# Outer products of the second half block moved to the tiles GH and GL, with VectorE's order changed for GL and the decayed C

**Trace summary.** The page is one execution under the profiler, slowest core; times in us unless marked ns, Lnnn a source line. Parts: engine busy times, 40 slices in busy tenths (PEclk is TensorE's granted clock), DMA queues, the critical chain, the costliest instruction groups (busy, mean ns, idle before and its releaser), DMA issues. The chain is left out here.

```text
span 1226.5 us, 22366 instructions
## 1 busy us (share of the span) xinstructions
PE 1053.3 (86%) x7476; PEld 927.3 (76%) x7476; DVE 897.0 (73%) x2370; ACT 582.9 (48%) x1325; POOL 356.1 (29%) x258
## 2 busy tenths in 40 slices
PE   5799999999999999999999999999998563596840
PEld 4788888898989888888888888888897453474520
DVE  7786969696969686968787787878696658485530
ACT  5644545454545454545455455454553223284530
POOL 2312121212130303030303030312213014777763
PEclk9899999999999999999999999999999685598775
DMA  8000110110110101010101020201010201499875
GB/s 260 35 2 35 36 35 36 36 36 35 36 36 36 52 19 53 19 65 6 65 7 70 1 70 2 69 18 53 1 53 1 98 34 35 126 220 198 163 100 65
DMA packets 42911, 70.98 MB, mean 58 GB/s; under 512 B 7866, under 2 KB 14778, under 8 KB 42786
## 3 DMA queue, kind: packets, MB, share of 16 engines
q1 hardware_dynamic: 33490, 48.17, 11.7%
q0 software_dynamic: 9312, 21.44, 9.4%
HBM read 42.20 MB, written 28.44 MB: 58 GB/s over the span
## 5 line engine op out<-in xcount | busy, mean ns | idle before, releaser
L384 PE MATMUL bank<-uL,WH 128*128 128x256 f32 x1088 | 323.2, 297 | 6.6 <-ACT XC L695 5.5
L384 PE MATMUL bank<-uH,WL 128*128 128x256 f32 x1088 | 308.5, 284 | 0.0
L384 PE MATMUL bank<-uH,WH 128*128 128x256 f32 x1088 | 307.9, 283 | 0.0
L384 PEld LDWEIGHTS bank<-uL,WH 128*128 128x128 f32 x1088 | 206.9, 190 | 21.4 <-ACT XC L695 7.2
L384 PEld LDWEIGHTS bank<-uH,WL 128*128 128x128 f32 x1088 | 207.4, 191 | 1.4
L384 PEld LDWEIGHTS bank<-uH,WH 128*128 128x128 f32 x1088 | 207.1, 190 | 0.0
L994 DVE SCALAR_TENSOR_TENSOR XC<-RAW,CW,XC 128x256 f32<-128x256 f32 x384 | 169.4, 510 | 0.0
L353 POOL TENSOR_TENSOR XC<-XC 128x512 f32<-128x512 f32 x48 | 62.1, 1295 | 219.6 <-ACT XC L742 218.1
L687 ACT COPY RAW<-bank 128x256 f32<-128x256 f32 x144 | 54.0, 375 | 149.2 <-DVE XC L994 102.6
L565 PE MATMUL bank<-OL,GH 128*128 128x512 f32 x256 | 104.2, 407 | 15.9 <-DVE GL L1125 15.9
L344 POOL COPY S<-SN 128x512 f32<-128x512 f32 x16 | 10.0, 625 | 360.3 <-PE bank L542 360.3
(11 more groups left out here) (227 smaller groups left out, 2225.8 us busy)
## 6 DMA issues: line engine op xcount, KB each, us to landing
U<-u SPq DMA_DIRECT2D x16, 512.0 KB, 3.7
X<-u SPq DMA_DIRECT2D x16, 512.0 KB, 3.8
out<-X SPq DMA_DIRECT2D x16, 512.0 KB, 2.8
normed<-XN SPq DMA_DIRECT2D x16, 512.0 KB, 2.8
W<-w SPq DMA_DIRECT2D x12, 256.0 KB, 3.8
W<-w SPq DMA_DIRECT2D x24, 128.0 KB, 4.2
XC<-w_in SPq DMA_DIRECT2D x2, 512.0 KB, 5.7
XD<-w_in SPq DMA_DIRECT2D x2, 512.0 KB, 7.4
```

The costliest lines, as they stand in the source:

```text
L384: mm = nc.tensor.matmul(out, w[:, c, wcols], x[:, c, ucols], start=k == 0, stop=k == 3 * DC - 1)
```

**Old kernel.**

| | before |
|---|---|
| median of 3 runs | 1226.91 us |
| profiled execution | 1228.33 us |
| its span | 1226.5 us |
| TensorE matmul busy | 1053.3 us (86%) |
| VectorE busy | 897.0 us (73%) |
| ScalarE busy | 582.9 us (48%) |
| GpSimd busy | 356.1 us (29%) |
| mean granted TensorE clock | 0.927 |

**Task.**

```python
zxbcdt = u @ W_in.T                       # u: layer norm of x
dt = softplus(dt + dt_bias)
xBC = silu(conv1d(xBC) + b_conv)          # 4 taps, per channel
A_dt = -exp(A_log) * dt                   # 8 heads
Lmat = exp(segsum(A_dt))                  # per head, lower triangle
Y_diag = einsum('bclhn,bcshn,bhcls,bcshp->bclhp', C, B, Lmat, x * dt)
states = einsum('bclhn,bhcl,bclhp->bchpn', B, decay_states, x * dt)
Y_off  = einsum('bclhn,bchpn,bhcl->bclhp', C, carried_states, exp(cumsum(A_dt)))
g = (Y_diag + Y_off + x * D) * silu(z)
out = x + (g * rsqrt(mean(g * g) + EPS) * norm_w) @ W_out.T
```

**Patch.** Four moves. GpSimd writes the products in parts of 4 heads; for q = 0 they go to AH and AL as before, for q = 1 to GH[half] and GL[half], and the wait before them is on the output projection of the block before (`p_out`) and no longer on the segment sums of q = 0. VectorE does `c_decay` (the decayed C, and ECE for `seg` and `carry`) right after `soft_a`, ahead of the second norm's statistics. VectorE does `low_part` 1 (GL for `project` 1) ahead of `soft_b`. TensorE does `gate_turn` behind piece 5 and `gates` behind the segment sums of q = 1.

```diff
-        def terms(n, q):
-
-            if last(n) and q == 1:
-                return [flat(x).rearrange("p (h l) -> p h l", h=HEADS) for x in (uH, uL)]
-            return AH[:, :, :], AL[:, :, :]
+        def terms(q, half):
+
+            if q == 1:
+                return [flat(x[half]).rearrange("p (h l) -> p h l", h=4) for x in (GH, GL)]
+            return [x[:, half * 4:half * 4 + 4, :] for x in (AH, AL)]
...
-                    if last(n) and q == 1:
-                        pool.wait_ge(p_piece, BLOCKS * NC)
-                    elif not (known(n) and n == 0 and q == 0):
-                        pool.wait_ge(p_seg, (n * Q + q) * 2)
-                    for part, src in zip(terms(n, q), (A1H[b], A1L[b])):
-                        pool.tensor_tensor(
...
+                    at(pool, (p_seg, p_out)[q], n * 4)
+                    for half in range(2):
+                        for part, src in zip(terms(q, half), (A1H[b], A1L[b])):
+                            pool.tensor_tensor(
...
-                pe.wait_ge(g_a, n * 2 * Q + 2 * q + 2)
+                pe.wait_ge(g_a, n * 8 + 2 * s + 2)
...
                 if back:
                     states(m, 0)
+                pieces(5)
                 if end and front:
                     gate_turn(n - 2)
-                pieces(5)
-                if end and front:
-                    gates(n - 2)
                 if back:
                     states(m, 1)
                     seg(m, 2)
                     seg(m, 3)
+                if end and front:
+                    gates(n - 2)
...
                 if front:
                     soft_a(n, b)
+                if back:
+                    c_decay(m, c)
                 if end and front:
                     norm2_stats(n - 2)
                     norm2_moments(n - 2)
...
                     norm1(n + 1)
-                if back:
-                    c_decay(m, c)
...
+                if back:
+                    low_part(m, c, 1)
                 if front and back:
                     soft_b(n, b)
-                if back:
-                    low_part(m, c, 1)
```

More of the change, by code:

```diff
@@ L329, in step @@
                 for q in range(Q):
-                    if last(n) and q == 1:
-                        pool.wait_ge(p_piece, BLOCKS * NC)
-                    elif not (known(n) and n == 0 and q == 0):
-                        pool.wait_ge(p_seg, (n * Q + q) * 2)
-                    for part, src in zip(terms(n, q), (A1H[b], A1L[b])):
-                        pool.tensor_tensor(
-                            part,
-                            src[:, q * HEADS:(q + 1) * HEADS].bitcast(F32).rearrange("p (h o) -> p h o", o=1).to_broadcast([P, HEADS, P]),
-                            up.rearrange("p (o l) -> p o l", o=1).to_broadcast([P, HEADS, P]), ALU.mult).then_inc(g_a, 1)
+                    at(pool, (p_seg, p_out)[q], n * 4)
+                    for half in range(2):
+                        for part, src in zip(terms(q, half), (A1H[b], A1L[b])):
+                            pool.tensor_tensor(
+                                part,
+                                src[:, q * HEADS + half * 4:q * HEADS + half * 4 + 4].bitcast(F32).rearrange("p (h o) -> p h o", o=1).to_broadcast([P, 4, P]),
+                                up.rearrange("p (o l) -> p o l", o=1).to_broadcast([P, 4, P]), ALU.mult).then_inc(g_a, 1)
             def keep(n, b):
@@ L501, in seg @@
                     pe.wait_ge(v_m, n * 4 + s - 1)
-                high, low = (x[:, half * 4:half * 4 + 4, :].rearrange("p h l -> p (h l)") for x in terms(n, q))
+                high, low = (x.rearrange("p h l -> p (h l)") for x in terms(q, half))
                 nc.tensor.matmul(LB[half][:, :], lowR[:, :], high, start=True, stop=False)
@@ L973, in soft_b @@
                 tap(n, 12)
-                at(dve, g_a, (n - 1) * 2 * Q)
+                at(dve, g_a, (n - 1) * 8)
                 nc.vector.tensor_copy(A1H[b][:, :], A1[b][:, :]).then_inc(v_dt, 1)
```

**Estimate beforehand.** The prediction took TensorE to bound the kernel: 1226.9 us, less 15 for GL and 7 for ECE, plus 8 for GpSimd's products delaying BD, gave 1213 us, range 1199 to 1229.

**After the run.** The kernel now needs 0.57% more time.

The changed kernel takes 1234.03 us (median of 6 runs, 1231.8 to 1236.99), the kernel before 1227.12 us in the same comparison (1225.71 to 1229.62). The ratio is 1.0057 with a 95% interval of 1.0037 to 1.0076: slower by some 7 us, where 14 us less had been forecast.

The account below looks back on a forecast made before the run.

Parts of the forecast that it names:

- GL, 15 us to be gained by moving `low_part` 1 ahead of `soft_b`: TensorE's wait of about 1 us per step ahead of the second output projection, 15.9 us in all, goes nearly whole: 15 us.
- ECE, its wait gone by moving `c_decay` and some 0.5 us of each step kept at BD: TensorE's 15.2 us wait ahead of the first segment sum goes; its states matmuls then wait for BD, keeping 7 us in all.
- The sum: The forecast's arithmetic for the whole kernel: 1226.9 - 15 - 7 + 8 = 1213 us.
- GpSimd's products, 0.6 us of delay per step and 8 us in all: Products of q = 1, now on top of VectorE's chain to ECE and BD, likeliest delay BD by 0.6 us per step.
- The collision itself: Products of q = 1, about 415.5 to 419.5 us, fall on VectorE's chain from the first norm factor to ECE and BD.
- the bound that was given beside it, 1.7 us: Limit on BD's delay: how much later VectorE's chain would end if it waited for GpSimd's last product.
- The slow case named beforehand: Small operations and products hold each other up; BD 2.4 us later in 14 steps, 34 us against 22 gained: about 1239 us.
- The gates' move, priced at nothing: Moving the gates was said only to change their place on TensorE; no term in the sum.

**Why the prediction was wrong.**

The main cause of the slowdown: GpSimd's outer products of the second half block, moved from behind VectorE's short chains to right behind the products of the first, hold VectorE's small dependent operations up, each for nearly a whole product. With these products left out and every new order kept, the kernel took 1205.5 us (ratio to before 0.9825), against 1234.0 us (1.0057) with them: they cost 28 us where they now stand. With the products' change alone in the kernel before it took 1247.6 us (1.0143), some 18 us more than before.

**GL, 15 us to be gained by moving `low_part` 1 ahead of `soft_b`: right in kind, slightly too large.** The wait went from 15.9 to 0.9 us. With this one move alone in the kernel before the time fell by 12 us (ratio 0.990); TensorE's wait for XD (x times dt), grown from 1.9 to 6.8 us, took back a part of the gain.

**ECE, its wait gone by moving `c_decay` and some 0.5 us of each step kept at BD: the sizes held, the place did not.** The wait fell from 15.2 to 1.6 us. What TensorE kept is 0.45 us per step, 0.29 us ahead of projection piece 4 and only 0.16 us at BD (2.7 us in all); both stops are there with and without the products of the second half block, and gone with c_decay put back. The larger one goes through ScalarE, whose root for the second norm now waits 1.69 us for VectorE's moments and stands ahead of the evacuation (its copy out of PSUM) for that piece. With c_decay put back in the changed kernel a step was 0.49 us longer (60.71 against 60.22), some 7 us over 14 steps; the medians, 1238.7 and 1234.0 us from separate comparisons, have intervals that overlap. The sum took off 7 us, the part kept, where 15.2 - 7 leaves 8; that slip is 1 us.

**GpSimd's products, 0.6 us of delay per step and 8 us in all: this step failed, in size and in who pays.** The collision itself was foreseen. The delay of BD was set at a third of the bound that was given beside it, 1.7 us, and measured 2.0 us, above the bound. Three more operations of the chain took 0.95 to 0.97 us where they had taken 0.16 or 0.17, the one ahead of them 0.60 in place of 1.30, and ECP and BD both ended 2.0 us later in the step. In place of 8 us the products cost some 18 us in the old orders, and 28 us in the new ones against none at all. The rows before the change pointed this way: the two small operations seen beside a product there had both ended with it (1.30 us for 2 columns, 1.82 for 3). In a chain each operation starts only when the last has ended, by then the next product is under way, and so each pays a product. Whether operations that don't need each other would be spared was not tried.

The payer was sought at BD. It sat earlier: TensorE stopped 0.68 us in each step at the broadcast of ECP (the exp of the summed A_dt), and 1.19 us ahead of projection piece 3, through ScalarE, whose exp for dt waits for VectorE's `soft_a` behind the same chain and stands in its fixed order ahead of the evacuation that frees the bank. Over the span the wait for ECP rose from 6.7 to 15.0 us and that for the evacuated pieces (XC) from 5.5 to 23.9; with the products left out they were 3.5 and 10.3. That path was in the code and not in the sum. The slow case named beforehand, small operations and products holding each other up beyond the bound, BD 2.4 us later in each step, 34 us lost and 22 gained, came within 5 us of the measured time and near the measured 2.0 us. But only one side was held up, as the products kept their 1.04 us each, and TensorE did not pay at BD.

The Trainium skill says, in "SBUF — State Buffer", section "SBUF: two separate sides", that VectorE and GpSimd share a pair of ports as "an exclusive lock, not a bandwidth split", taken for a whole instruction by whichever starts first, and that on VectorE's side this concerns operations in a 2-port mode, or with two SBUF inputs while the GpSimd operation reads SBUF. By that rule, the trace agrees: operations on 2 columns in SBUF ended with the product beside them (416.47 against 416.45), and one with PSUM as its source took 1.41 us with and without a product. That it is this lock and not another link between the two engines no run here shows.

**Not the orders.** The moves of the gates, of `c_decay` and of `low_part` are all in the kernel of 1205.5 us, which is 22 us faster than before. The gates' move, priced at nothing, was not timed alone. Nor is it that the products now share GH and GL with the gated output: VectorE's and ScalarE's waits ahead of writing these tiles, 57.9 and 18.1 us, are the same with the products left out. The products found no free place in the two later positions tried either: held back until TensorE had read the first half block's for its segment sums, they met the second norm's factor (0.93 to 0.96 us in place of 0.16 or 0.17), TensorE waited 38.8 us for BD, and the kernel took 1263.4 us; held back until VectorE had written BD (the decayed B), they met the convolution of B and C (three taps in 3.04 us in place of 1.53), TensorE waited 17.4 us for `mix` of the first half block, which frees its bank, and it took 1244.2 us. Both times also hold stretches at half the TensorE clock, below.

**What to carry to other kernels.**

Before GpSimd's work is moved, list what VectorE does in the new place: here a wide operation that reads PSUM was not touched (1.41 us with and without a product), while each link of a chain of tiny dependent operations in SBUF paid up to one GpSimd operation (0.95 to 0.97 us in place of 0.16 or 0.17). Then follow the late result on every engine with a fixed order, since the one that pays may be a third engine's instruction that stands behind a small wait. A transfer of work that shortens no wait is best timed alone: here `low_part`'s move alone gained 12 us and the products' move alone lost some 18, and each of the two could have been kept or dropped by itself.

**What the runs showed of the hardware.**

In two of the kernels tried, the granted TensorE clock fell to half in a part of the steps: in one with TensorE waits of 1.3 us, and in one with waits of up to 3.5 us. Windows of the kernel with the products held to BD (us, busy time of each engine, granted clock as a share of full speed, share of DMA, GB/s):

```profile
core 0: us, PE busy (x) PEld busy (x) DVE busy (x) ACT busy (x) POOL busy (x), PEclk, DMA share, GB/s
...
438.00:442.00 4.00, 3.96 (x44) 3.37 (x40) 3.90 (x5) 1.71 (x4) 3.55 (x4) 1.00 0.37 139
442.00:446.00 4.00, 2.73 (x20) 2.37 (x20) 3.92 (x12) 0.84 (x2) 0.00 (x0) 1.00 0.42 129
446.00:450.00 4.00, 4.00 (x23) 4.00 (x23) 4.00 (x15) 2.65 (x6) 0.00 (x0) 0.57 0.00 0
450.00:456.00 6.00, 6.00 (x56) 5.52 (x55) 3.19 (x11) 3.58 (x7) 0.00 (x0) 1.00 0.00 0
```

TensorE waited 1.3 us at the segment sums of q = 1 (to 443.27), worked on at the full clock until 446 us, and then the clock stood at 1.2 GHz for most of 4 us, with TensorE busy throughout; 23 matmuls were done there in 4 us, where the next 6 us held 56. A step of this kernel took 59.7 us at the full clock and 61.3 or 62.9 with such a stretch, so a part of its 1244.2 us, and of the 1263.4 us of the run with waits of up to 3.5 us for BD, is this and not the wait itself. In the latter the one step of the middle at the full clock took 60.7 us, the others up to 64.4. The changed kernel has stops of 0.68, 1.19, 0.29 and 0.16 us in a step, and its granted clock is 1.00 in every step from 100 to 940 us. Why the clock fell in some steps with the wait of 1.3 us and not in others was not tried.
